# Graph attention then attention: the scores' column, mask and slope taken from TensorE and ScalarE to VectorE, another order of loads and steps

**Profile.** One profiled execution on the slowest core, in us unless ns is written; L12 is line 12 of the kernel. 1 busy time (PEld: TensorE's weight loads), 2 busy tenths in 40 slices (PEclk: granted clock), 3 DMA queues, 4 the chain that ended last, 5 costly groups with the idle time before them and its releaser, 6 DMA issues.

```text
span 169.6 us, 4515 instructions; the slowest of 8 cores (168.0 to 169.6 us)
## 1 busy us (share of the span) xinstructions
PE 158.8 (94%) x1167; PEld 134.3 (79%) x1167; DVE 111.8 (66%) x337; ACT 120.0 (71%) x416; POOL 38.4 (23%) x57
## 2 busy tenths in 40 slices
PE   5998999999999999999999999999999989999960
PEld 2467989978987899889988898888878969877640
DVE  1468449962375536526986885994679887688673
ACT  4245589999999899489748256859728868879800
POOL 0034000200054000030464444355312241011012
PEclk9999999999999999999999999999999999999998
DMA  4899997000000000000000000000000001000002
GB/s 64 223 301 291 254 236 235 29 0 4 2 0 0 6 0 0 2 4 0 0 0 4 2 2 6 0 0 2 4 31 2 4 2 35 31 6 31 33 16 81
DMA packets 5128, 8.22 MB, mean 48 GB/s; under 512 B 432, under 2 KB 3824, under 8 KB 4976
## 3 DMA queue, kind: packets, MB, share of 16 engines
q1 hardware_dynamic: 5024, 7.87, 16.4%
q10 hardware_dynamic: 80, 0.07, 0.1%
HBM read 6.89 MB, written 1.05 MB: 47 GB/s over the span
## 4 chain that ended last, share of the span: by engine, by line
PE 75%; DVE 6%; issue 6%; DMA 5%; ACT 3%; SPq 2%; POOLq 0%; POOL 0%; DVEq 0%; ACTq 0%
PE psum L518 17%; PE psum L506 8%; DMA const<-consts 5%; PE psum L564 4%; PE psum L555 4%; PE psum L655 4%; PE psum L627 4%; DVE p3t_all L939 3%; PE psum L615 3%; PE psum L455 3%; PE psum L647 2%; PE psum L461 2%; PE psum L457 2%; PE psum L539 2%; PE psum L609 2%
## 5 line engine op out<-in xcount | busy, mean ns | idle before, releaser
L518 PE MATMUL psum<-wout,em_all 128*128 128x258 f32 x128 | 29.5, 381 | 0.0
L518 PEld LDWEIGHTS psum<-wout,em_all 128*128 128x128 f32 x128 | 23.8, 190 | 3.4 <-issue 0.2
L821 ACT ACTIVATE e_all<-psum,nb 128x128 f32<-128x128 f32 x64 | 22.6, 380 | 4.3 <-DVE nb L1042 4.2
L1134 POOL TENSOR_TENSOR rstd<-ve,neg_half 128x1 f32<-128x1 f32 x24 | 13.8, 577 | 40.5 <-DVE ve L990 40.5
L1124 POOL TENSOR_TENSOR gat<-gat,bias 128x256 f32<-128x256 f32 x8 | 6.1, 758 | 48.9 <-PE psum L539 48.9
L506 PE MATMUL psum<-p1t,wh 128*128 128x128 f32 x128 | 15.7, 277 | 0.1
L506 PEld LDWEIGHTS psum<-p1t,wh 128*128 128x128 f32 x128 | 15.0, 192 | 0.6 <-issue 0.4
L959 DVE SCALAR_TENSOR_TENSOR em_all<-em_all,psum 128x512 f32<-128x512 f32 x16 | 10.6, 683 | 5.5 <-ACT em_all L736 5.5
L821 ACT ACTIVATION_READ_ACCUMULATOR e_all<-psum,nb 128x1 f32 x64 | 14.1, 221 | 0.0
L696 ACT ACTIVATE wh<-psum 128x344 f32<-128x344 f32 x24 | 10.6, 456 | 4.5 <-PE psum L461 4.3
L1042 DVE TENSOR_REDUCE nb<-psum 128x4 f32<-128x512 f32 x16 | 10.6, 680 | 3.1 <-PE psum L615 3.1
(11 more groups left out here) (133 smaller groups left out, 401.7 us busy)
## 6 DMA issues: line engine op xcount, KB each, us to landing
wout<-w_out SPq DMA_DIRECT2D x1, 1024.0 KB, 12.2
xn<-x SPq DMA_DIRECT2D x1, 1024.0 KB, 17.8
out<-fin SPq DMA_DIRECT2D x8, 128.0 KB, 1.7
ffn_w<-w_ffn SPq DMA_DIRECT2D x1, 768.0 KB, 14.2
em_all<-w_chunk SPq DMA_DIRECT2D x2, 344.0 KB, 6.5
xt<-x_t SPq DMA_DIRECT2D x1, 512.0 KB, 8.4
gt<-w_attn SPq DMA_DIRECT2D x2, 256.0 KB, 10.6
row<-rows SPq DMA_DIRECT2D x1, 384.0 KB, 16.0
```

The lines of the kernel that those rows point to most:

```text
L518: last = mm(dst, em[g % R_EM][:, t, :], wout[:, t, :], start=(t == 0), stop=(t == HT - 1))
L821: last = activation(e3[g % R_E3][:, i, :], tile(f"sc{r}", g)[:, t * N:(t + 1) * N], ACT.Exp, bias=nb3[g][:, i:i + 1], accum_out=sum3[g][:, ...
L1134: P.tensor_tensor(rstd[i][g][:, :], ve[i][g][:, :], neg_half[:, :], ALU.pow).then_inc(s_rstd[i], 1)
```

**Timings so far.**

- time, median of 3 (lowest, highest): 171.59 us (171.38, 172.65)
- the profiled execution's own time: 171.21 us
- its span on the slowest core: 169.6 us (cores: 168.0 to 169.6)
- TensorE matmul busy: 158.8 us (94%)
- TensorE weight load busy: 134.3 us (79%)
- ScalarE busy: 120.0 us (71%)
- VectorE busy: 111.8 us (66%)
- GpSimd busy: 38.4 us (23%)

**Reference program.**

```
Wh = x @ W[h]                                   # graph attention, 4 heads; x [64, 128, 256]
f1, f2 = Wh @ a[h, :256], Wh @ a[h, 256:]
e = leaky_relu(f1[:, None] + f2[None, :], 0.01)
e = where(adj > 0, e, -1e9);  P = softmax(e);  h = elu(P @ Wh)
out = elu(the same with one head on concat(h), W_out, a_out)
y = layernorm(relu(out @ w1 + b1) @ w2 + b2 + out) * gamma + beta
x1 = layernorm(x + y)
q, k, v = x1 @ Wq.T + bq, x1 @ Wk.T + bk, x1 @ Wv.T + bv       # 8 heads of 32
z = softmax(where(adj == 0, -inf, q k^T / sqrt(32))) v @ Wo.T + bo
result = layernorm(x1 + z)
```

**Patch.** The scores tile holds f2 alone. VectorE adds f1 and the mask in one instruction per head (scores1, scores2) and applies the slope as max(0.01 e, e) in another (leaky1, leaky2). The Prelu steps of ScalarE and the mask products of the two graph attention layers on TensorE are gone (those of the last attention stay). The bf16 identity is cast later, as only the last attention needs it. The loads come in another order. The places of all steps, the banks and the fill products are set anew; the order tables and the bank table are shown only by their ends here.

```diff
 PROGRAM = {
     "tensor": [
-        ("spread_a", (0, 1, 5, 7)),
-        ("features0", (2, 4, 10, 12, 18, 19, 20, 22)),
-        ("features1", (3, 6, 8, 9, 11, 46, 78, 83)),
-        ("features2", (13, 14, 16, 23, 25, 26, 43, 44)),
-        ("scores1", (15, 17, 21, 30, 34, 35, 49, 71)),
+        ("spread_a", (0, 1, 2, 3)),
+        ("features0", (4, 5, 6, 7, 15, 17, 36, 37)),
+        ("features1", (8, 9, 10, 11, 22, 23, 25, 41)),
+        ("features2", (12, 13, 18, 19, 21, 33, 34, 35)),
+        ("scores1", (14, 16, 20, 26, 28, 38, 39, 49)),
...
     "vector": [
...
-        ("masks", (6,)),
-        ("max1", (14, 17, 21, 27, 28, 30, 41, 55)),
-        ("fold_out", (16, 18, 20, 22)),
+        ("masks", (11,)),
+        ("scores1", (13, 16, 21, 26, 28, 38, 49, 63)),
+        ("leaky1", (15, 18, 23, 33, 40, 41, 52, 65)),
+        ("max1", (17, 20, 30, 39, 42, 43, 62, 67)),
+        ("fold_out", (25, 27, 34, 37)),
...
+        ("scores2", (51, 53, 64, 77, 87, 114, 125, 143)),
+        ("leaky2", (54, 55, 66, 78, 89, 116, 127, 144)),
...
 FILL = {
-    ("spread_a", 0): 9,
-    ("features1", 0): 2,
+    ("spread_a", 0): 8,
+    ("features0", 0): 5,
+    ("features0", 1): 1,
 }
...
             load_x(0)
-            for c, part in enumerate((w_chunk0, w_chunk1, w_chunk2)):
-                sp.dma_start(w_in[:, :, chunk[c]], part).then_inc(s_win[c], 16)
-                if c == 0:
-                    load_x(1)
+            load_chunk(0, w_chunk0)
+            load_x(1)
             load_x(2)
+            load_chunk(1, w_chunk1)
+            load_chunk(2, w_chunk2)
+            sp.dma_start(const[:, :], consts).then_inc(s_const_in, 16)
             sp.dma_start(adj_i[:, :], adj).then_inc(s_adj, 16)
-            sp.dma_start(const[:, :], consts).then_inc(s_const_in, 16)
             load_x(3)
...
             def scores1(g):
...
-                if g == 0:
-                    pe.wait_ge(s_gatmask, 2)
-                mm(dst.rearrange("p (h n) -> p h n", n=N), ident_bf[:, :],
-                   gat_mask[:, :].unsqueeze(1).to_broadcast([128, GH, N]), start=True, stop=False, skip_group_check=True)
                 for h in range(GH):
-                    last = mm(dst[:, h * N:(h + 1) * N], wh[g % R_WH][:, F2_AT + h:F2_AT + h + 1].to_broadcast([128, 128]),
-                              ident, start=False, stop=(h == GH - 1), is_transpose=True, skip_group_check=True)
+                    last = transpose(dst[:, h * N:(h + 1) * N],
+                                     wh[g % R_WH][:, F2_AT + h:F2_AT + h + 1].to_broadcast([128, 128]), ident)
                 last.then_inc(s_s1, 1)
...
             def scores2(g):
                 pe.wait_ge(*read_out("wo", g))
                 dst = take("s2", g)
-                mm(dst[:, 0:N], ident_bf[:, :], gat_mask[:, :], start=True, stop=False, skip_group_check=True)
-                mm(dst[:, 0:N], wh2[:, g, F + 1:F + 2].to_broadcast([128, 128]), ident, start=False, stop=True,
-                   is_transpose=True, skip_group_check=True).then_inc(s_s2, 1)
+                transpose(dst[:, 0:N], wh2[:, g, F + 1:F + 2].to_broadcast([128, 128]), ident).then_inc(s_s2, 1)
...
-            def leaky1(g):
-
-                b = g % R_E1
-                act.wait_ge(s_s1, g + 1)
-                wait(act, s_p1tmm, g - R_E1 + 1)
-                for h in range(GH):
-                    last = activation(e1[b][:, h, :], tile("s1", g)[:, h * N:(h + 1) * N], ACT.Prelu,
-                                      bias=wh[g % R_WH][:, F1_AT + h:F1_AT + h + 1], alpha=LEAKY)
-                last.then_inc(bank_of("s1", g), 1)
...
-            def leaky2(g):
-                act.wait_ge(s_s2, g + 1)
-                wait(act, s_p2tmm, g - R_E2 + 1)
-                activation(e2[g % R_E2][:, :], tile("s2", g)[:, 0:N], ACT.Prelu, bias=wh2[:, g, F:F + 1],
-                           alpha=LEAKY).then_inc(bank_of("s2", g), 1)
...
+            def leaky(dst, src):
+                return V.scalar_tensor_tensor(out=dst, in0=src, scalar=LEAKY, in1=src, op0=ALU.mult, op1=ALU.max)
...
             def masks(_):
 
-                dve.wait_ge(s_const_in, 16)
-                V.tensor_copy(ident_bf[:, :], ident).then_inc(s_gatmask, 1)
                 dve.wait_ge(s_adj, 16)
                 link(V.tensor_copy(adj_f[:, :], adj_i[:, :]))
-                V.tensor_scalar(gat_mask[:, :], adj_f[:, :], 0.0, MASKED, ALU.is_le, ALU.mult).then_inc(s_gatmask, 1)
+                link(V.tensor_scalar(gat_mask[:, :], adj_f[:, :], 0.0, MASKED, ALU.is_le, ALU.mult))
 
             def late_masks(_):
 
+                dve.wait_ge(s_const_in, 16)
+                V.tensor_copy(ident_bf[:, :], ident).then_inc(s_masks, 1)
...
+            def scores1(g):
+
+                b = g % R_E1
+                dve.wait_ge(s_s1, g + 1)
+
+                wait(dve, s_p1tmm, g - R_E1 + 1)
+                for h in range(GH):
+                    last = V.scalar_tensor_tensor(out=e1[b][:, h, :], in0=tile("s1", g)[:, h * N:(h + 1) * N],
+                                                  scalar=wh[g % R_WH][:, F1_AT + h:F1_AT + h + 1], in1=gat_mask[:, :],
+                                                  op0=ALU.add, op1=ALU.add)
+                last.then_inc(bank_of("s1", g), 1)
+
+            def leaky1(g):
+                b = g % R_E1
+                dve.wait_ge(*read_out("s1", g))
+                leaky(e1[b][:, :, :], e1[b][:, :, :]).then_inc(s_lk1, 1)
+
             def max1(g):
-                dve.wait_ge(*read_out("s1", g))
+                dve.wait_ge(s_lk1, g + 1)
                 V.tensor_reduce(nm1[g][:, :], e1[g % R_E1][:, :, :], AX.X, ALU.max, negate=True).then_inc(s_nm1, 1)
...
+            def scores2(g):
+                b = g % R_E2
+                dve.wait_ge(s_s2, g + 1)
+                wait(dve, s_p2tmm, g - R_E2 + 1)
+                V.scalar_tensor_tensor(out=e2[b][:, :], in0=tile("s2", g)[:, 0:N], scalar=wh2[:, g, F:F + 1],
+                                       in1=gat_mask[:, :], op0=ALU.add, op1=ALU.add).then_inc(bank_of("s2", g), 1)
+
+            def leaky2(g):
+                b = g % R_E2
+                dve.wait_ge(*read_out("s2", g))
+                leaky(e2[b][:, :], e2[b][:, :]).then_inc(s_lk2, 1)
```

More of the change, by code:

```diff
@@ L11 @@
     "tensor": [
-        ("spread_a", (0, 1, 5, 7)),
[7 rows of a table removed]
-        ("features_out_a", (32, 47, 51, 64, 67, 89, 102, 118)),
-        ("features_out_b", (33, 48, 52, 65, 68, 91, 103, 119)),
[3 rows of a table removed]
[L25 to L30, removed]
[6 rows of a table removed]
@@ L37 @@
-        ("out_projection", (138, 145, 161, 167, 175, 185, 190, 191)),
+        ("spread_a", (0, 1, 2, 3)),
[7 rows of a table added]
+        ("features_out_a", (44, 47, 54, 63, 74, 87, 89, 105)),
+        ("features_out_b", (45, 48, 55, 66, 79, 95, 99, 107)),
[3 rows of a table added]
+        ("transpose_gat", (69, 70, 85, 91, 98, 116, 124, 129)),
+        ("ffn_up", (75, 94, 120, 136)),
+        ("ffn_down", (81, 82, 96, 102, 126, 127, 140, 142)),
+        ("transpose_x1", (100, 101, 118, 119, 141, 143, 154, 157)),
+        ("keys", (108, 122, 151, 162)),
@@ L38 @@
+        ("queries", (110, 128, 150, 163)),
[6 rows of a table added]
+        ("out_projection", (152, 153, 161, 177, 181, 185, 190, 191)),
     ],
     "scalar": [
-        ("x_hi", (0, 2, 6, 7, 11, 18, 19, 22)),
-        ("w_heads_hi", (1, 3, 5)),
[10 rows of a table removed]
-        ("attn_hi", (41, 42, 43)),
-        ("wo_out", (45, 66, 71, 93, 95, 120, 132, 147)),
[3 rows of a table removed]
[L57 to L60, removed]
@@ L61 @@
-        ("k_out", (134, 155, 168, 182)),
-        ("q_out", (137, 160, 174, 185)),
[3 rows of a table removed]
-        ("rb_out", (148, 161, 170, 178, 186, 190, 196, 201)),
-        ("p3t_out0", (156, 158, 171, 177, 183, 193, 198, 200)),
+        ("x_hi", (0, 2, 4, 5, 12, 17, 19, 22)),
+        ("w_heads_hi", (1, 7, 9)),
[4 rows of a table added]
+        ("attn_hi", (27, 30, 31)),
[5 rows of a table added]
+        ("wo_out", (55, 61, 68, 82, 98, 112, 115, 121)),
+        ("exp2", (66, 67, 78, 91, 103, 114, 120, 125)),
+        ("p2t_out", (69, 70, 88, 94, 106, 118, 124, 128)),
@@ L68 @@
+        ("exp_gat", (73, 74, 99, 100, 109, 119, 126, 133)),
+        ("gt_out", (86, 87, 101, 107, 113, 127, 137, 143)),
+        ("hidden_out", (92, 111, 134, 147)),
+        ("x1t_hi_out", (116, 117, 129, 130, 150, 152, 160, 161)),
+        ("k_out", (122, 136, 158, 166)),
+        ("q_out", (123, 141, 156, 168)),
[3 rows of a table added]
+        ("rb_out", (138, 144, 154, 162, 169, 177, 182, 185)),
+        ("p3t_out0", (145, 149, 153, 165, 173, 175, 181, 184)),
     ],
     "vector": [
-        ("x_lo", (0, 4, 7, 8, 10, 12, 13, 15)),
+        ("x_lo", (0, 3, 5, 6, 10, 12, 14, 19)),
@@ L71 @@
         ("split_a", (1,)),
-        ("fold_heads", (2, 5, 9, 11)),
-        ("w_low0", (3,)),
-        ("masks", (6,)),
-        ("max1", (14, 17, 21, 27, 28, 30, 41, 55)),
```

(63 more changed lines are left out.)

**Outcome.** Faster: a run takes 1.4% less time than it did.

| | before | after |
|---|---|---|
| time, median | 171.67 us (171.38 to 172.65) | 169.47 us (169.04 to 169.81) |
| ratio, 95% interval | | 0.986 (0.982 to 0.990) |
| the profiled execution's own time | 171.21 us | 169.8 us |
| spans of the cores | 168.0 to 169.6 us | 164.1 to 168.1 us |
| TensorE matmul busy | 158.8 us | 156.3 us |

The kernel became 1.4% faster, about 2.2 us (169.47 after 171.67 us). The experiments show that the terms of the forecast were nevertheless not the ones that made it.

The account below looks back on a forecast made before the run. The prediction took TensorE to bound the kernel, busy 158.8 of 169.6 us. From 171.6 us it took 2.2 for mask products and 1.0 for the start, and added 0.6 for new waits: 169.0 us, range 166.4 to 172.2.

Parts of the forecast that it names:

- TensorE's mask products: Graph attention layers: removing eight 512-column products (0.22 us each) and eight 128-column ones (0.06 us each) saves 2.2 us.
- earlier start: Until 15.6 us: earlier x and later cast allow four or five feature products; gives back 0.5 to 1.5 us, taken as 1.0.
- new waits: Before 40 us and after 80 us: fuller VectorE and a 0.6 us longer chain to the softmax cost 0.6 us.
- what leaves TensorE shortens the run: Whole kernel: TensorE, busy 158.8 of 169.6 us, is the bound, so work taken from it shortens the run.
- work moved from ScalarE to VectorE counts only if it makes TensorE wait: Whole kernel: ScalarE loses 12 us and VectorE gains 17 us, which matters only where TensorE then waits.
- The warning of a slower outcome: VectorE, crowded by folds up to 35 us and busy later, holds up TensorE: 5 us of waits, 173.5 us; slower chance 0.12.

**Why the prediction was right in its number and wrong in its terms.**

The forecast of 169.0 us was made of three terms: 2.2 us less for TensorE's mask products, 1.0 us less for an earlier start, and 0.6 us more for new waits. The kernel took 169.47 us (before 171.67 us). The direction and the size hold; none of the three terms is borne out as it stood, and the number came out by luck.

**That what leaves TensorE shortens the run: this step failed.** TensorE was busy 94% of the span, and 2.2 us of products did leave it (its rows show the 0.22 us product gone). But with products of the same size put back the changed kernel took 169.63 us, ratio 0.9888 beside 0.986, so they account for about 0.5 us of the 2.2 us gained (from nothing to 1.6 us by the intervals). With the mask products simply left out of the kernel before, it gained 0.5%, 0.8 us. A busy share of 94% did not mean that every piece of work counts: in the kernel before ScalarE was busy 35.3 of the 40 us from 40 to 80 us, its exponentials ran without a gap, and TensorE waited for them as soon as its own work became shorter. Without the products its idle time in that stretch rose from 0.6 to 1.6 us. In the changed kernel more than half of the saved time went into waits between 30 and 48 us. Only when these were mended did the products cost their size: 168.73 us with them and 166.66 us without.

**What made the gain.** The main cause of the measured outcome is not the removed products but what came with them, ScalarE's relief and the new order of loads and steps: with the products back, the kernel was still 1.1% (0.6 to 1.6%) faster than before, of 1.4%. Two parts of it are shown to be needed. ScalarE's relief is one: with 40 passes of the size of the removed ones (Prelu, the slope) back in front of its exponentials the changed kernel took 175.44 us beside 169.31, and TensorE idled 5.3 us between 40 and 80 us. The forecast held that work moved from ScalarE to VectorE counts only if it makes TensorE wait; it left out that ScalarE, with 35.3 of 40 us busy, was nearly a limit itself. The load order is the other: with the old order of loads the kernel took 172.19 us, because TensorE waited up to 3.2 us for x and on three of eight cores fell to the lower clock (granted clock 0.58 from 12 to 20 us on the slowest). Both numbers are measured in an order that was made for the change, so they say that the part is needed there and do not add up to shares of the 2.2 us. How the gain splits between relief, start and the orders of the steps stays open; the later cast of the identity and the new order of steps alone were not tried.

**The start: 1.0 us forecast, next to nothing found on the cores that set the time.** The forecast was that four or five feature products in halves would be finished or under way by 15.6 us, in place of two. On the five cores whose clock rose early four to five were finished by then, on the three late ones two to three; before it was two to three and a half. The slowest core of both traces, core 6, had finished two, as before. Its span fell by 1.5 us, which is the 2.2 us of products less 0.6 us of more idle time after 15 us, and leaves next to nothing for the start. On the cores whose TensorE reached 2.4 GHz early the first feature product started at 7.5 to 8.0 us and they ended at 164.1 to 166.3 us. On the late cores the five fill products ran at half rate and it started at 9.5 to 10.0 us; they ended at 167.3 to 168.1 us, and the time is theirs. The forecast took one core's start for all and put about 1 us on the fills, which took 2.1 us there. Without the fills (and with the weights' conversions later) the time was 166.0 instead of 166.66 us, so the fills are a small part: the first feature product then ran at the lower clock itself, 2.45 us to the next product in place of 1.16 us. "TensorE: Matmul & The Clock Gate" of the Trainium skill, section "What's actually happening", says that the moment of the change of clock depends on how the kernel start falls and that "it's run-variable"; the traces agree, since other cores were late in each profiled run, with 2 us between them.

**New waits: 0.6 us forecast, 2.5 to 2.8 us found.** This term was too small by more than four times, and its mechanism was only half right. The forecast charged it to VectorE's added passes, fuller stretches and a longer way to the softmax. VectorE did get 17.3 us more to do (111.8 to 129.1 us), as forecast (17 us), but from 40 us on TensorE idled less than before, 1.0 us where it had been 1.8 us. The warning of a slower outcome named VectorE crowded by its folds up to 35 us, and on four cores TensorE did wait for VectorE there, 1.5 to 2.0 us. But the cause was not VectorE's added passes. ScalarE's conversions of the last attention's weights had moved to an early place: on four cores ScalarE stood 2.2 to 3.2 us before their transfer, and TensorE waited 1.8 to 2.8 us behind it; on the others TensorE waited because GpSimd's part of the same work ran beside VectorE's folds, which then took 1.5 instead of 0.42 us. After the wait some cores ran partly at 1.2 GHz (granted clock 0.61 from 32 to 36 us on one), six of eight in one profiled execution and two in another, with nearly the same time; and the slowest core of the first, core 6, kept 1.00. So in these two executions the lower clock is not what set the time. With these conversions alone moved later the kernel took 166.66 us, 2.8 us less (2.5 us by the ratios to the kernel before); with only GpSimd's part held back behind the folds 168.71 us, and every fold took 0.42 us. "SBUF — State Buffer" of the Trainium skill, section "SBUF: two separate sides", says that VectorE instructions with two inputs in SBUF and GpSimd instructions that read SBUF share a port pair that one of them holds for a whole instruction. This case agrees: folds and slopes, with two SBUF inputs, were stretched beside GpSimd's work, and four scores passes in a row, with one input in PSUM, took 1.13 us wholly beside it on one core and 1.12 us alone.

So the errors cancelled, by luck. With the one place in ScalarE's order put right the change brings 5.0 us by the medians (171.67 to 166.66 us) and 4.9 us by the ratio. Of these some 2.1 us are the products (168.73 less 166.66 us; 2.7 us by the ratios, with an interval from 1.8 to 3.6), close to the 2.2 us of the forecast; the other 2.9 us are ScalarE's relief, the start and the orders together, for which the forecast had 1.0 us. As made, the change gave 2.8 us of it back between 28 and 48 us, for which the forecast had 0.6 us. 1.9 us too little on one side and 2.2 us too little on the other left a sum that looked right. These parts depend on each other and are not fixed prices: with the products in place the later conversions bring 0.9 us (169.63 to 168.73 us) and not 2.8. Part of it is that the products fill 1.2 us of the time in which TensorE waits between 30 and 48 us; the rest is not explained.

**What to carry to other kernels.**

A share of 94% for one engine does not make its work the price of the kernel where a second engine stands at 88% in the same stretch: leave the work out of the old kernel and put it back as a dummy into the new one, before believing a sum. When a table of places moves, look at every step in it that waits for a transfer or that shares SBUF with another engine, and not only at the steps that the change is about; here one early place of a side task hid about half of what the change could bring. And compare the start on all cores: here the core that ended last was mostly one whose clock rose late.

**What the runs showed of the hardware.**

- The same fold, 128x256 with two inputs in SBUF, took 0.42 us alone and 1.48 to 1.51 us beside GpSimd's 128x512 subtractions, each time about the length of one of these (1.31 to 1.45 us).
- At the start some cores ran TensorE at the lower clock until 10 us or more (core 6 of the changed kernel until about 13 us), others only until about 5 us, in the same execution; five 512-column products took 2.1 or 1.1 us. The granted clock of the records reads 1.00 in both.
- After a wait of 2 to 3 us the granted clock fell on some cores and not on others: after waits of 2.0 us on both, core 6 kept 1.00 throughout and core 0 had a mean of 0.91 from 30 to 48 us; on core 3, after 2.83 us, it was 0.61 from 32 to 36 us. How many cores fell differed between two executions of the same kernel, six and two of eight.
